# One output instead of two in a vision tower's expert stage: fenced expert tiles, shared output added to rows loaded back

### What is the reference?

```python
h3 = mixing_block(h2)                       # with its residual
xm = layernorm(h3)
topk_idx, tw = route(xm)                    # 4 of 16 experts for each token
shared = (silu(xm @ sh_gate_w) * (xm @ sh_up_w)) @ sh_down_w
routed = sum over the token's 4 experts of tw * ((silu(xm @ gate_w[e]) * (xm @ up_w[e])) @ down_w[e])
out = h3 + shared + routed                  # 4096 x 256
```

### What was edited?

Every slot tile adds to `out`. The wait of an add is now for all adds in flight if its tile is the first of an expert (a table `fences` holds 16 there and 0 elsewhere, and GpSimd reads an entry into a register for each tile), and otherwise for the adds four and more tiles back. The shared experts' output no longer has a tensor of its own: the stored `h3` rows are loaded back into the buffer `sh_y` (lag 8 on SyncE), VectorE adds the product to them, and the sum is stored to `out`. `odd_out` and the four final DMAs are gone. Tiles behind the last real one each get a block of pad rows of their own, 16 in `rows_dram` and 17 in `out` in place of one each; these are written in stage A, and numbered by one further DMA of single elements.

```diff
-COMBINE = 4
-PAD_ROWS = P
+PAD_BLOCKS = EXPERTS
+PAD_ROWS = P * (1 + PAD_BLOCKS)
...
             def begin_rows():
                 sp.wait_ge(c_consts, C_CONSTS)
-                sp.wait_ge(pad_known, 1)
-                sp.dma_start(rows_dram[EXPERTS * REGION:, :], pad_rows[:]).then_inc(zeros_stored, 16)
-                sp.dma_start(out[TOKENS:, :], pad_rows[:, 0:DIM]).then_inc(zeros_stored, 16)
+                sp.wait_ge(vec_setup, 4)
+                sp.dma_start(rows_dram[EXPERTS * REGION:, :].rearrange("(b p) w -> p b w", p=P),
+                             pad_rows[:].unsqueeze(1).to_broadcast([P, PAD_BLOCKS, ROW])).then_inc(zeros_stored, 16)
+                sp.dma_start(out[TOKENS:, :].rearrange("(b p) d -> p b d", p=P),
+                             pad_rows[:, 0:DIM].unsqueeze(1).to_broadcast([P, 1 + PAD_BLOCKS, DIM])).then_inc(zeros_stored, 16)
...
-            def begin_odd():
-                sp.dma_start(odd_out[TOKENS:, :], pad_rows[:, 0:DIM]).then_inc(zeros_stored, 16)
+            def number_pads():
+                sp.wait_ge(zeros_stored, 32)
+                sp.dma_start(rows_dram[EXPERTS * REGION:, ID:ID + 1].rearrange("(b p) w -> p b w", p=P),
+                             pad_ids[:, 1:].bitcast(F32).unsqueeze(2), allow_slow_non_contiguous=True).then_inc(zeros_stored, 16)
...
             def store_shared(g, j):
                 was_read(sp, g, "down", j)
                 for i in range(2):
-                    sp.dma_start(of_item(odd_by_item, i, g, j), sh_y[64 * i:64 * i + 64, j % 2]
+                    sp.dma_start(of_item(out_by_item, i, g, j), sh_y[64 * i:64 * i + 64, j % 2]
                                  ).then_inc(sh_stored[j % 2], 16)
...
+            def load_back(g, j):
+                at_least(sp, h3_stored[j % 2], (g * 2 + j // 2 + 1) * 32 + 16)
+                at_least(sp, sh_stored[j % 2], (g * 2 + j // 2) * 32 + 16)
+                for i in range(2):
+                    sp.dma_start(sh_y[64 * i:64 * i + 64, j % 2], of_item(out_by_item, i, g, j)
+                                 ).then_inc(h3_back[j % 2], 16)
...
-            pipeline(sp, B_TURNS, B_PER, [(load_h1, 0), (load_experts, 0), (store_shared, SHARED_LAG + 2), (store_h3, 4),
+            pipeline(sp, B_TURNS, B_PER, [(load_h1, 0), (load_experts, 0), (store_shared, SHARED_LAG + 2), (load_back, SHARED_LAG + 1), (store_h3, 4),
                                           (load_down, 4), (end_regions, 5), (first_rows, 6)], peel=3)
...
             def add_out(g, j):
...
                 pool.wait_ge(d_read["down"], t + 1)
-                at_least(pool, added[(j - 2) % G], ((j - 2) // G + 1) * 16)
+                if t > 0:
+                    fence_now = pool.value_load(fences[0:1, t:t + 1], min_val=0, max_val=16)
+                    for u in range(max(t - G + 1, 0), t):
+                        pool.wait_ge(added[u % G], 16 if u < G else fence_now + (u // G) * 16)
                 pool.sem_inc(pool_fence, 1)
-                pool.indirect_dma_start(out if j % 2 == 0 else odd_out,
-                                        bass.IndirectOffsetOnAxis(ap=xg[:, j % XG, ID:ID + 1].bitcast(I32), axis=0),
+                pool.indirect_dma_start(out, bass.IndirectOffsetOnAxis(ap=xg[:, j % XG, ID:ID + 1].bitcast(I32), axis=0),
                                         y[:, j % G, :], None, compute_op=ALU.add).then_inc(added[j % G], 16)
...
-            for k in range(COMBINE):
-                rows = slice(k * (TOKENS // COMBINE), (k + 1) * (TOKENS // COMBINE))
-                wide = [x[rows, :].rearrange("(p q) d -> p (q d)", p=P) for x in (out, odd_out)]
-                pool.dma_start(wide[0], wide[1], accum_op=ALU.add,
-                               max_dma_last_dim=8192).then_inc(combined, 16)
-            pool.wait_ge(combined, 16 * COMBINE)
...
             def shared_out(g, j):
                 made(dve, g, "down", j)
-                at_least(dve, sh_stored[j % 2], (g * 2 + j // 2) * 32 + 16)
-                dve.tensor_copy(sh_y[:, j % 2].rearrange("p t d -> p (t d)"), ps[:, b_bank("down", j), :]
-                                ).then_inc(b_read["down"], 1)
+                at_least(dve, h3_back[j % 2], (g * 2 + j // 2 + 1) * 32)
+                dve.tensor_tensor(sh_y[:, j % 2].rearrange("p t d -> p (t d)"), ps[:, b_bank("down", j), :],
+                                  sh_y[:, j % 2].rearrange("p t d -> p (t d)"), ALU.add).then_inc(b_read["down"], 1)
...
                 dve.tensor_copy(tile_expert[:], tile_e[:]).then_inc(experts_known, 1)
+                do(dve.tensor_tensor(fence[:, 1:], tile_e[:, 1:], tile_e[:, 0:SLOT_TILES - 1], ALU.not_equal))
+                do(dve.tensor_scalar(fence[:, 1:], fence[:, 1:], 16.0, None, ALU.mult))
+                dve.tensor_copy(fences[:, 1:], fence[:, 1:]).then_inc(experts_known, 1)
```

More of the change, by code:

```diff
@@ L194, in build @@
         h1_dram = dram("h1_dram", (TOKENS, DIM))
-        rows_dram = dram("rows_dram", (EXPERTS * REGION + P, ROW))
-        odd_out = dram("odd_out", (TOKENS + PAD_ROWS, DIM))
+        rows_dram = dram("rows_dram", (EXPERTS * REGION + PAD_BLOCKS * P, ROW))
         out = io["out"]
@@ L302, in build @@
         pad_rows = sb("pad_rows", [P, ROW])
-        pad_no = sb("pad_no", [P, 1])
+        pad_no = sb("pad_no", [P, 1 + PAD_BLOCKS])
+        pad_ids = sb("pad_ids", [P, 1 + PAD_BLOCKS], I32)
+        fence = sb("fence", [P, SLOT_TILES])
+        fences = sb("fences", [P, SLOT_TILES], I32)
         expert_no = sb("expert_no", [P, EXPERTS])
@@ L452, in build @@
         c_consts = sem("c_consts")
-        pad_known = sem("pad_known")
         taken_done = sem("taken_done")
@@ L464, in build @@
         w_copied = sem("w_copied")
-        combined = sem("combined")
+        h3_back = [sem(f"h3_back{j}") for j in range(2)]
         rows_loaded = [sem(f"rows_loaded{j}") for j in range(XG)]
@@ L582, in _ @@
                     out_weights()
-            begin_odd()
+            number_pads()
             with sp.Fori(3, GROUPS) as g:
@@ L594, in _ @@
             out_by_item = out[0:TOKENS, :].rearrange("(i q t s) d -> s i q t d", q=ITEMS, t=H, s=2)
-            odd_by_item = odd_out[0:TOKENS, :].rearrange("(i q t s) d -> s i q t d", q=ITEMS, t=H, s=2)
             for j in range(G):
@@ L643, in load_rows @@
             def load_rows(t):
-                row = sp.value_load(tile_rows[t % P:t % P + 1, t // P:t // P + 1], min_val=0, max_val=EXPERTS * REGION)
+                row = sp.value_load(tile_rows[t % P:t % P + 1, t // P:t // P + 1], min_val=0, max_val=EXPERTS * REGION + (PAD_BLOCKS - 1) * P)
                 sp.dma_start(xg[:, t % XG, :], rows_dram[bass.ds(row, P), :]).then_inc(rows_loaded[t % XG], 16)
@@ L715, in _ @@
             pool.wait_ge(c_consts, 12)
-            iota(pad_no[:], [[1, 1]], TOKENS, 1)
+            iota(pad_no[:], [[P, 1 + PAD_BLOCKS]], TOKENS, 1)
             iota(expert_no[:], [[1, EXPERTS]], 0, 0)
@@ L839, in _ @@
             pool.wait_ge(zeros_stored, 48)
+            pool.wait_ge(experts_known, 2)
             for k in range(2):
@@ L1062, in key_bias @@
                     dve.wait_ge(c_consts, C_CONSTS)
-                    dve.tensor_copy(pad_rows[:, ID:ID + 1].bitcast(I32), pad_no[:]).then_inc(pad_known, 1)
+                    dve.tensor_copy(pad_rows[:, ID:ID + 1].bitcast(I32), pad_no[:, 0:1]).then_inc(vec_setup, 1)
+                    dve.tensor_copy(pad_ids[:], pad_no[:]).then_inc(vec_setup, 1)
             def tok_stats(g, j):
@@ L1341, in slot_tables @@
                 do(dve.tensor_tensor(my_block[:], my_block[:], my_start[:], ALU.subtract))
-                do(dve.tensor_scalar(my_block[:], my_block[:], float(EXPERTS * REGION // P), float(P), ALU.min, ALU.mult))
+                do(dve.tensor_scalar(my_block[:], my_block[:], float(P), None, ALU.mult))
                 dve.tensor_copy(tile_rows[:], my_block[:]).then_inc(rows_known, 1)
```

### Where does the old version spend its time?

How to read it: one execution, slowest core, us unless ns; L and a number is a source line. 1 busy time by engine, 2 the same in 40 slices (tenths; PEclk the granted TensorE clock), 3 DMA queues, 4 the chain that set the end, 5 groups by cost and what they waited for, 6 DMA issues and landing times. The chain is left out here.

```text
span 1455.7 us, 31942 instructions
## 1 busy us (share of the span) xinstructions
PE 1364.5 (94%) x11002; PEld 1194.4 (82%) x11002; DVE 765.0 (53%) x2180; ACT 632.4 (43%) x1311; POOL 679.9 (47%) x902
## 2 busy tenths in 40 slices
PE   7999999994999999999999998989999999999990
PEld 6888888873787788888888887868999999999990
DVE  6778777752246775555555554653333333333330
ACT  1664565552233333333333332312655655655650
POOL 5444444431344765554444443540555555555552
PEclk9999999996999999999999999999999999999995
DMA  8532233204200211111111111263555555555557
GB/s 315 158 131 92 89 101 97 104 15 155 116 16 27 71 60 41 55 48 55 55 48 50 47 40 43 80 231 99 90 101 99 96 100 100 97 99 98 98 88 130
DMA packets 84025, 132.31 MB, mean 91 GB/s; under 512 B 12864, under 2 KB 69056, under 8 KB 82624
## 3 DMA queue, kind: packets, MB, share of 16 engines
q1 hardware_dynamic: 51984, 84.74, 18.0%
q0 software_dynamic: 27312, 41.83, 16.3%
q10 hardware_dynamic: 4608, 4.20, 0.8%
HBM read 77.75 MB, written 57.16 MB: 93 GB/s over the span
## 5 line engine op out<-in xcount | busy, mean ns | idle before, releaser
L1667 PE MATMUL ps<-fc_w 128*128 128x128 f32 x2288 | 278.9, 275 | 0.3 <-ACT fc_w L990 0.3
L1667 PEld LDWEIGHTS ps<-fc_w 128*128 128x128 f32 x2288 | 266.8, 192 | 0.5 <-ACT fc_w L990 0.5
L1392 DVE TENSOR_TENSOR uv_w<-uv_w,ps 128x256 f32<-128x256 f32 x143 | 60.2, 421 | 257.2 <-ACT uv_w L1008 257.2
L850 POOL DMA_INDIRECT out<-o_w,work x72 | 111.9, 1554 | 132.9 <-DVE o_w L1401 129.7
L1000 ACT ACTIVATE fc_w<-expert_gu 128x1024 f32 x143 | 151.2, 1057 | 38.0 <-issue 38.0
L850 POOL DMA_INDIRECT odd_out<-o_w,work x71 | 110.4, 1554 | 94.1 <-DVE o_w L1401 87.8
L832 POOL DMA_INDIRECT rows_dram<-work,to_rows x128 | 127.9, 999 | 51.2 <-issue 51.2
L1684 PE MATMUL ps<-expert_d,uv_w 128*128 x572 | 147.2, 380 | 0.1
L1549 PE MATMUL ps<-work,sh_gu 128*128 128x256 f32 x512 | 118.9, 392 | 6.2 <-DVE work L1220 6.0
L765 POOL TENSOR_TENSOR b_var<-b_mv,eps_col 128x2 f32<-128x2 f32 x48 | 9.6, 201 | 245.0 <-DVE b_mv L1143 244.8
L1549 PE MATMUL ps<-expert_d,fc_w 128*128 128x256 f32 x512 | 117.1, 388 | 2.3 <-ACT expert_d L940 2.3
(11 more groups left out here) (206 smaller groups left out, 2575.1 us busy)
## 6 DMA issues: line engine op xcount, KB each, us to landing
work<-rows_dram SPq DMA_DIRECT2D x143, 144.0 KB, 2.5
expert_gu<-in_x SPq DMA_DIRECT2D x32, 384.0 KB, 3.7
expert_gu<-in_xT SPq DMA_DIRECT2D x32, 384.0 KB, 3.1
h_dram<-work ACTq DMA_DIRECT2D x32, 128.0 KB, 1.7
work<-h_dram SPq DMA_DIRECT2D x32, 128.0 KB, 2.8
out<-work SPq DMA_DIRECT2D x32, 128.0 KB, 2.4
odd_out<-work SPq DMA_DIRECT2D x32, 128.0 KB, 2.4
expert_d<-in_expert_d SPq DMA_DIRECT2D x1, 4096.0 KB, 14.6
```

The lines of the kernel that those rows point to most:

```text
L850: pool.indirect_dma_start(out if j % 2 == 0 else odd_out, bass.IndirectOffsetOnAxis(ap=xg[:, j % XG, ID:ID + 1].bitcast(I32), axis=0), y[: ...
L1392: dve.tensor_tensor(hT[:, j % G].rearrange("p k t -> p (k t)"), act_g[:, j % G, :], ps[:, b, FE:2 * FE], ALU.mult).then_inc(d_read["gu"], 1)
L1667: ins = pe.matmul(ps[:, b, c * P:(c + 1) * P], w_now[:, j % 2, k, c * P:(c + 1) * P], xgT[:, j % G, k, :], start=(k == 0), stop=(k == KD - 1))
```

### How fast was the old version?

| what | us |
|---|---|
| median of 3 runs | 1458.12 |
| the profiled execution, its own time | 1457.48 |
| its span in the profile | 1455.7 |
| 560 to 980 us (stage B, a stretch): TensorE busy / GpSimd busy | 408.43 / 206.33 |
| 1018 to 1420 us (stage D): TensorE busy / GpSimd busy | 402.00 / 217.58 |
| 1420 to 1456 us (the end): TensorE busy / GpSimd busy | 2.85 / 8.12 |
| an indirect add of stage D, issue to landing: min / median / max | 3.6 / 3.8 / 4.6 |
| the load of a block of rows in stage D, issue to landing, median | 2.5 |
| load of 128 KB of h1 in stage B / store of 128 KB of shared output, issue to landing, median | 2.8 / 2.4 |

### What was expected?

TensorE was taken to bound the kernel until stage D's last add, with an unhidden tail behind it. 1458.1 - 23.5 (final sum) + 5 (load backs) + 2 (fence leftovers) gave about 1441.5 us, range 1433 to 1454.

### Did it help?

Faster: a run takes 0.97% less time than it did.

| | median us | runs | ratio to before (95%) |
|---|---|---|---|
| before | 1458.32 | 1458.08 to 1460.86 | |
| changed | 1445.11 | 1444.09 to 1445.79 | 0.9903 (0.9892 to 0.9915) |

The changed kernel is 1.0% faster, 13.2 us. In the profiled executions the span went from 1455.7 to 1443.3 us. From the page of the changed kernel, the span and the busy time of each engine (us, share of the span, instructions).

The account below looks back on a forecast made before the run.

Parts of the forecast that it names:

- The final sum, -23.5 us: After stage D's last add: the final sum is a tail nothing hides, so removing it saves about 23.5 us.
- The load backs where stage B ends, +5 us: End of stage B: last load backs queue on SyncE behind eight row loads and a store, delaying stage D by 5 us.
- The fenced adds, +2 us: Stage D: about fifteen fences delay an add some 2 us each, against four buffers; leftovers at the end cost 2 us.
- The register read, 2.3 to 2.75 us for an add: Stage D on GpSimd: register read some 0.45 us; with three register waits an add takes 2.3 to 2.75, under 2.88 us.
- the way to a slower kernel that was feared: Stage D: read and waits take 1.25 us or more, GpSimd needs 3.1 us an add; about 1471 us; slower 0.06.
- The larger pads, 0: Stage A: the larger pad stores should hide; no time was added for them.

### Why was the prediction right, and where it was off?

The forecast was 1441.5 us (1433 to 1454), faster; measured were 1445.11, from 1458.32 before. Its terms were -23.5, +5 and +2 us; in the profiled executions they came out at -23.6, +6.6 and +4.4. So the time lies over the forecast because 11 us were given back and not 7. Stage A is the embedding and attention, stage B the 16 items (0 to 15) with the shared experts, stage D the 143 tiles of the routed experts. Term by term:

**The final sum, -23.5 us: right.** The step was that the four DMAs behind the last add are hidden by nothing. The changed kernel's last add is 7.2 us from the end, the old one's was 30.8: 23.6 us. The kernel before with the final sum left out alone took 1434.63 us against 1457.58. This is the main cause of the outcome: the change wins because it takes about 23 us off the tail, and it wins only 13.2 us because about 11 us are given back ahead of the last add.

**The load backs where stage B ends, +5 us: near in size, in part by luck.** The step was that the last load back stands in SyncE's queue behind the eight row loads and behind the store of the item before, and moves the begin of stage D from 1011.35 by 5 us. Measured from VectorE's shared addition of item 11 (971.11, before 971.00), stage D begins 6.6 us later (1018.09). The place that the step named gave only 2.1 us of them: from the addition of item 14 to that of item 15 it is 5.60 us in place of 3.46. By its figures the step had added the store's issue, the load's issue and the landing on top of the old time, but the 3.46 us run beside them. The other 4.5 us it did not have. The load back of item 13 came late, behind sixteen stores of pads and a store of shared output, so that its addition began at 998.54 in place of 995.63, 2.8 us later as measured from item 11. TensorE idled 3.67 us for it, and its clock fell to a mean of 0.81 for the next 9 us, in which 32 matmuls took 8.83 us for 7.14: 1.7 us. That the load back is the cause was shown from both sides. Without the load back the stretch from item 11 to stage D took 40.36 us, as before (40.35; 46.98 changed), and the kernel 1439.85 us. With the load back only put ahead of the store in SyncE's order it took 41.93 us, and the kernel 1442.07.

What makes the price is the order in one queue that issues in turn. The load back of an item stands behind the store of the item before, that store waits for its own addition, and so addition, store, load and landing follow one another where the stage runs out. With the load back issued one item earlier it needed the buffer whose store stood just ahead of it: SyncE stood still until that store had landed, the row loads came 7 us later, the stretch took 47.98 us, and the kernel 1449.34 us, slower than the changed one. The page of the Trainium skill "DMA: Bandwidth & Descriptors", section "Two DMAs through the same engine are not ordered", tells the issuing engine to wait on the first DMA's semaphore before it issues a dependent one. The waits of SyncE in these traces are of that kind; no run here leaves one out.

**The fenced adds, +2 us: mis-sized, with two of its grounds wrong.** They cost 4.4 us by the trace: stage D is 3.7 us longer (414.19 us in place of 410.52), nearly all of it behind two places where TensorE waits for rows, and 0.75 us come ahead of the last add. With the adds sent to two outputs in turn again, without fences, and no final sum, these waits were gone and the kernel took 1441.39 us, 3.7 us less than the changed one (2.3 by the ratios to the kernel before). The step took fifteen fences, each some 2 us late, spread out, with leftovers at the end. There were seven on this input, four of them in a row. A fence did delay an add by about 1.8 us (about 4.6 us from one to the next in place of 2.87), and a single one was swallowed by the buffers; but four in a row left TensorE without rows for 1.64 us. The first five adds waited for one another too, with no fence, by the constant 16 in the code, which the prediction read past; that left another gap of 1.21 us. With constants in place of the table and these waits gone, the first adds stood 2.4 to 2.9 us apart and this gap did not come. Nothing was left over at the end, where the step had put its 2 us.

**The register read, 2.3 to 2.75 us for an add: wrong in kind.** It was priced as time of GpSimd in every add, still under the 2.88 us of a tile. Adds that were ready still followed each other in 1.86 us, 1.55 busy and 0.30 idle, as before. The read and the waits appear as delay behind the last result, not as throughput: 3.80 us from TensorE's last group to the last add, and 3.06 us with constants in their place. So the way to a slower kernel that was feared, GpSimd setting the pace at 3.1 us, never came near. (Its own sum is off a little: 31 us on top of 1441.5 are 1472.5 us, not 1471.)

**The larger pads, 0: right.** 2304 and 2176 KB are stored in stage A in place of 144 and 128 KB, landing in 9.5 and 15.9 us. TensorE was busy 287.05 us of the first 300, before 287.19, and item 11 comes at 971.11 against 971.00. No run left the larger pads out alone, and the begin of stage B moves by up to 4 us from one execution to the next (348.4 to 352.4 in eight traces), so a microsecond could hide here.

**What stays open.** How far constants in place of the register reads could help: the kernel took 1444.68 us with them, no clear difference, while in its trace the gap behind the first adds, near 1050, was gone and TensorE was slower where stage D begins. Each of the five kernels with load backs loses some 1.5 to 4.6 us to the lower clock around the begin of stage D, by the longer times of the same matmuls, but each in another place; no run here held the clock up.

### What carries over to other kernels?

Work behind the last result is worth its full length, and work inside the pipeline in its place is worth less than its length if it has slack: look first at where the slack ends, which is where a stage runs out. If a store and a dependent load share one in-order queue, write down for each item what stands ahead of the load, and put the load ahead of whatever waits for the neighbouring item; two swapped entries were worth 3 us here. But a load moved so early that it needs the store just ahead of it makes the queue stand still, and cost 4 us. Price a fence by how many can follow each other in the data, not by their number; and look at the first rounds of a counter, where a wait may be stricter than the rule that it stands for.

### What did the runs show that was not expected?

- A register read and three register waits ahead of an indirect DMA on GpSimd did not lengthen the closest distance of two such DMAs (1.86 us with them, 1.85 without), but came 0.75 us late behind a result that they had to wait for.
- Idle times of TensorE of much the same length were followed by the lower clock in some cases and not in others: after 3.67 us the next 32 matmuls took 8.83 us, after 2.63 us 7.14; after 4.49 us ahead of stage D 16 matmuls took 3.17 us, after 2.98 us 2.05, after 2.89 us, with the adds to two outputs, 3.78; and after 2.41 us, in the kernel with the load back ahead of the store, the granted clock was 0.72 again.
- Two indirect adds of which one waits for the other's landing stand 4.4 to 4.9 us apart (once 5.7), where adds with no such wait stand 1.86 us apart.
